# The order of the work before attention group 0 in a fused embedding, latent attention and MoE kernel

### What does this kernel compute?

```python
h = emb[tokens] + pos                                 # (4, 512, 256)
q, k, v = heads(layernorm(h) @ c_attn_w.T + c_attn_b) # 16 heads of 16
q_lat = rope(q @ q2l_w.T + q2l_b)                     # 32 per head
k_lat = rope(k @ kv2l_w.T + kv2l_b)
v_lat = v @ kv2l_w.T + kv2l_b
att = softmax(causal((q_lat @ wqk_w.T + wqk_b) @ k_lat.T * 32 ** -0.5))
y = (att @ v_lat) @ l2o_w.T + l2o_b
h = h + heads_joined(y) @ cproj_w.T + cproj_b
out = h + moe(layernorm(h))                           # 16 experts, 4 chosen, 2 shared
```

### What does the change do?

Ahead of group 0 the order of the pieces is new: the row work of sequence 1 and the bias rows of both sequences go behind the work on stacks and maxima, the first k stack is loaded ahead of the low part of the q latents, the value rows go between the maximum tiles of group 0, and rope half 3, the statistics and the normalisation of sequence 1 go behind the transpose of the maxima. Group 0's q transfers are issued by ScalarE instead of SyncE. The product of value weights runs on TensorE ahead of the first q latents, in another PSUM bank, and its split is a piece of its own (fold_split). Semaphores that covered several loads are split, so that a wait names the load it needs.

```diff
     pieces = [("embed", 0), *both("stats", "norm1", 0), ("fold_qk", 0), ("xnorm", "norm1", 0), ("fold_qk", 1),
-              ("fold_qk", 2), ("fold_qk", 3), ("xT", 0, 0), ("latent_biases",), ("xT", 0, 1), ("fold_values",),
-              ("embed", 1), *both("bias", 0)]
-    pieces += [*both("rope", 0), *both("rope_sum", 0), *both("rope_parts", 0), *both("rope", 1), ("latq", 0),
-               ("latq_lo", 0), ("qload", 0), *both("rope_sum", 1), *both("rope_parts", 1), ("kload", 0), ("kload", 1),
-               *both("rope", 2), *both("rope_sum", 2), ("latq", 1), ("latq_lo", 1), ("qload", 1), ("fold_rest",),
-               *both("rope_parts", 2), *both("stats", "norm1", 1), *both("vproj", 0), *both("rope", 3),
-               *both("rope_sum", 3)]
+              ("fold_qk", 2), ("fold_qk", 3), ("xT", 0, 0), ("latent_biases",), ("xT", 0, 1), ("fold_values",)]
+    pieces += [*both("rope", 0), *both("rope_sum", 0), *both("rope_parts", 0), *both("rope", 1), ("fold_rest",),
+               ("latq", 0), *both("rope_sum", 1), *both("rope_parts", 1), ("kload", 0), ("latq_lo", 0), ("qload", 0),
+               ("fold_split",), *both("rope", 2), ("latq", 1), ("latq_lo", 1), ("kload", 1), ("qload", 1),
+               *both("rope_sum", 2), *both("rope_parts", 2), ("embed", 1)]
     pieces += spread_over([("max", 0, u) for u in range(NMX)] + [("maxT", 0)],
-                          [(0.40, ("rope_parts", 3, 0)), (0.45, ("rope_parts", 3, 1)), (0.68, ("xnorm", "norm1", 1)),
-                           (0.85, ("bias", 1, 0)), (0.90, ("bias", 1, 1)), (0.90, ("embed", 2))])
+                          [(0.20, ("vproj", 0, 0)), (0.50, ("vproj", 0, 1))])
+    pieces += [*both("rope", 3), *both("stats", "norm1", 1), *both("rope_sum", 3), *both("rope_parts", 3),
+               ("xnorm", "norm1", 1), *both("bias", 0), *both("bias", 1), ("embed", 2)]
...
-            for dst, name in ((consts[:], "consts"), (rope_cos[:], "rope_cos"), (rope_sin[:], "rope_sin")):
-                sp.dma_start(dst, io[name]).then_inc(const_in, 16)
-            sp.dma_start(lat32[:], io["lat32"]).then_inc(consts_in, 16)
+            sp.dma_start(consts[:], io["consts"]).then_inc(const_in, 16)
+            for dst, name in ((rope_cos[:], "rope_cos"), (rope_sin[:], "rope_sin")):
+                sp.dma_start(dst, io[name]).then_inc(tables_in, 16)
+            sp.dma_start(lat32[:], io["lat32"]).then_inc(lat_in, 16)
             sp.dma_start(raw_rest, io["raw_rest"]).then_inc(raw_in, 16)
-            sp.dma_start(masks[:], io["masks"]).then_inc(consts_in, 16)
+            sp.dma_start(masks[:], io["masks"]).then_inc(masks_in, 16)
...
+        def q_parts(eng, dma, g):
+
+            stack = qstack[g % NSTACK]
+            eng.wait_ge(latq_hi, g + 1)
+            for row in (0, L):
+                dma(stack[row:row + L, :, :].bitcast(F32),
+                    qlat[g % 2][0][:].bitcast(F32)).then_inc(q_in[g % NSTACK], 16)
+            eng.wait_ge(latq_lo, g + 1)
+            dma(stack[2 * L:3 * L, :, :].bitcast(F32), qlat[g % 2][1][:].bitcast(F32)).then_inc(q_in[g % NSTACK], 16)
+
         def sp_qload(sp, g):
-
-            stack = qstack[g % NSTACK]
             if g >= NSTACK:
                 sp.wait_ge(st_mm, ST_UNITS * (g - NSTACK + 1))
-            sp.wait_ge(latq_hi, g + 1)
-            for row in (0, L):
-                sp.dma_start(stack[row:row + L, :, :].bitcast(F32),
-                             qlat[g % 2][0][:].bitcast(F32)).then_inc(q_in[g % NSTACK], 16)
-            sp.wait_ge(latq_lo, g + 1)
-            sp.dma_start(stack[2 * L:3 * L, :, :].bitcast(F32),
-                         qlat[g % 2][1][:].bitcast(F32)).then_inc(q_in[g % NSTACK], 16)
+            if g >= 1:
+                q_parts(sp, sp.dma_start, g)
+
+        def act_qload(act, g):
+            if g == 0:
+                q_parts(act, nc.scalar.dma_start, g)
...
         def pe_fold_values(pe):
-            pe.wait_ge(consts_in, 32)
+            pe.wait_ge(lat_in, 16)
             pe.wait_ge(bias_ready, 1)
             nc.tensor.matmul(pv_bank[:, 0:P], lat32[:, 0:P], lat32[:, P:2 * P], start=True,
                              stop=True).then_inc(m_mm, 1)
         def pe_fold_rest(pe):
             pe.wait_ge(raw_in, 16)
             pe.wait_ge(m_ready, 1)
+            pe.wait_ge(fold_hi, 1)
+            pe.wait_ge(fold_lo, 1)
             for c in range(NC):
                 for hf in range(2):
-                    mm = nc.tensor.matmul(fold_banks[4][:, c * C + hf * P:c * C + (hf + 1) * P],
+                    mm = nc.tensor.matmul(fold_banks[0][:, c * C + hf * P:c * C + (hf + 1) * P],
                                           raw_vrows[:, hf, c * P:(c + 1) * P], l2o_kv2l, start=True, stop=True)
...
                 wait_k_stack(pe, g)
                 if g == 0:
-                    pe.wait_ge(fold_hi, 5)
-                    pe.wait_ge(fold_lo, 5)
+                    pe.wait_ge(masks_in, 16)
+                    pe.wait_ge(fold_hi, 4)
+                    pe.wait_ge(fold_lo, 4)
...
             if g == 0:
                 pe.wait_ge(minus_ready, len(kstack))
+                pe.wait_ge(fold_hi, 5)
+                pe.wait_ge(fold_lo, 5)
...
-        def act_fold_rest(act):
+        def act_fold_split(act):
             nc.scalar.copy(wcp[0][:].rearrange("p g c -> p (g c)"), raw_wcp).then_inc(raw_hi, 1)
             act.wait_ge(fold_mm, 6)
-            nc.scalar.copy(folded(0, 4), fold_banks[4][:]).then_inc(fold_hi, 1)
+            nc.scalar.copy(folded(0, 4), fold_banks[0][:]).then_inc(fold_hi, 1)
...
         def dve_rope(dve, u, s):
             if u == 0 and s == 0:
+                dve.wait_ge(tables_in, 32)
                 dve.wait_ge(bias_ready, 1)
```

More of the change, by code:

```diff
@@ L328, in build_program @@
         fold_banks = banks[2:7]
-        tok_in, raw_qk_in, raw_in, consts_in = sem("tok_in"), sem("raw_qk_in"), sem("raw_in"), sem("consts_in")
-        const_in = sem("const_in")
+        tok_in, raw_qk_in, raw_in, masks_in = sem("tok_in"), sem("raw_qk_in"), sem("raw_in"), sem("masks_in")
+        const_in, tables_in, lat_in = sem("const_in"), sem("tables_in"), sem("lat_in")
         pos_in, ident_in = sem("pos_in"), sem("ident_in")
@@ L534, in pool_bias @@
             if b == 0:
-                pool.wait_ge(const_in, 48)
+                pool.wait_ge(const_in, 16)
             pool.wait_ge(xn_ready, NT * (norms.index(("norm1", b)) + 1))
@@ L580, in pe_setup @@
                 mm.then_inc(fold_mm, 1)
-            pe.wait_ge(const_in, 48)
+            pe.wait_ge(const_in, 16)
             for k in range(8):
@@ L792, in act_latq @@
             if g == 0:
-                act.wait_ge(const_in, 48)
+                act.wait_ge(const_in, 16)
             if g >= 2:
@@ L855, in dve_latent_biases @@
         def dve_latent_biases(dve):
-            dve.wait_ge(const_in, 48)
+            dve.wait_ge(const_in, 16)
             dve.wait_ge(fold_mm, 5)
@@ L870, in dve_fold_values, with dve_fold_split @@
                                     ALU.subtract).then_inc(raw_lo, 1)
-        def dve_fold_rest(dve):
+        def dve_fold_split(dve):
             dve.wait_ge(raw_hi, 2)
@@ L877, in dve_fold_rest @@
             dve.wait_ge(fold_hi, 5)
-            nc.vector.tensor_tensor(folded(1, 4), fold_banks[4][:], folded(0, 4).bitcast(F32),
+            nc.vector.tensor_tensor(folded(1, 4), fold_banks[0][:], folded(0, 4).bitcast(F32),
                                     ALU.subtract).then_inc(fold_lo, 1)
@@ L1509, in build_program @@
                        gate_up=pe_gate_up, hidden=pe_hidden, down=pe_down),
-            "act": dict(fold_qk=act_fold_qk, fold_values=act_fold_values, fold_rest=act_fold_rest, xT=act_xT,
+            "act": dict(qload=act_qload, fold_qk=act_fold_qk, fold_values=act_fold_values, fold_split=act_fold_split, xT=act_xT,
                         rope_parts=act_rope_parts, latq=act_latq, score=act_score, pv_out=act_pv_out, yT=act_yT,
@@ L1514, in build_program @@
             "dve": dict(embed=dve_embed, fold_qk=dve_fold_qk, latent_biases=dve_latent_biases,
-                        fold_values=dve_fold_values, rope_sum=dve_rope_sum, fold_rest=dve_fold_rest, stats=dve_stats,
+                        fold_values=dve_fold_values, rope_sum=dve_rope_sum, fold_split=dve_fold_split, stats=dve_stats,
                         xnorm=dve_xnorm, xT=dve_xT, rope=dve_rope, rope_parts=dve_rope_parts, latq_lo=dve_latq_lo,
```

### What did one profiled run look like?

One profiled execution on the slowest core, in us unless ns is written; L12 is line 12 of the kernel. 1 busy time (PEld: TensorE's weight loads), 2 busy tenths in 40 slices (PEclk: granted clock), 3 DMA queues, 4 the chain that ended last, 5 costly groups with the idle time before them and its releaser, 6 DMA issues.

```text
span 640.6 us, 11630 instructions
## 1 busy us (share of the span) xinstructions
PE 534.6 (83%) x3814; PEld 427.3 (67%) x3814; DVE 416.2 (65%) x913; ACT 272.6 (43%) x529; POOL 262.1 (41%) x253
## 2 busy tenths in 40 slices
PE   4668999989999799999977976678899999999600
PEld 3456666656776577766754745668899999999600
DVE  6776665766769867696765644627755457775642
ACT  2121345434553444544523555444566556555200
POOL 6824341361313504233077425310576043641673
PEclk9787799989999999999979768968999999999955
DMA  7368869787696894969768544213698577984342
GB/s 236 102 87 111 106 130 175 142 146 130 84 182 123 143 165 66 183 116 165 100 158 236 200 157 124 96 46 120 212 289 269 173 214 220 287 254 146 110 127 78
DMA packets 71896, 99.36 MB, mean 155 GB/s; under 512 B 8320, under 2 KB 51872, under 8 KB 71840
## 3 DMA queue, kind: packets, MB, share of 16 engines
q1 hardware_dynamic: 62336, 72.66, 53.5%
q0 software_dynamic: 6912, 18.88, 9.7%
q10 hardware_dynamic: 2592, 7.08, 3.1%
HBM read 35.55 MB, written 37.75 MB: 114 GB/s over the span
## 4 chain that ended last, share of the span: by engine, by line
PE 57%; DVE 19%; POOL 7%; issue 7%; DMA 6%; ACT 3%; SPq 1%; ACTq 0%; POOLq 0%; DVEq 0%
PE bank L1379 13%; PE bank L1438 6%; PE bank L668 5%; PE bank L689 5%; PE bank L638 5%; PE bank L725 4%; PE bank L650 4%; DVE rowmax L951 4%; PE bank L706 4%; PE bank L1310 3%; DVE prod L932 3%; POOL xg_dram L1281 2%; DMA qstack<-rowmaxT 2%; PE bank L1399 2%; PE bank L670 2%
## 5 line engine op out<-in xcount | busy, mean ns | idle before, releaser
L951 DVE TENSOR_REDUCE rowmax<-bank 128x1 f32<-128x512 f32 (+3 forms) x176 | 108.3, 636 | 57.0 <-PE bank L670 56.5
L805 ACT ACTIVATE probs<-bank 128x512 f32<-128x512 f32 x160 | 93.2, 598 | 98.5 <-PE bank L691 96.9
L1379 PE MATMUL bank<-wall,xb_hi 128*128 (+1 forms) x512 | 99.6, 292 | 7.4 <-issue 7.2
L689 PE MATMUL bank<-qstack,kstack 97*128 97x512 f32 (+3 forms) x256 | 90.7, 406 | 10.6 <-DMA qstack<-rowmaxT 8.6
L543 POOL TENSOR_TENSOR prod<-prod 128x512 f32<-128x512 f32 x28 | 35.2, 1277 | 149.6 <-DVE prod L932 149.6
L668 PE MATMUL bank<-kstack,qstack 96*128 96x512 f32 (+3 forms) x256 | 93.3, 410 | 3.5 <-DVE rowmax L951 3.1
L1281 POOL DMA_INDIRECT xg_dram<-xrow,slot x64 | 62.9, 983 | 67.5 <-DVE slot L1246 48.7
L1379 PEld LDWEIGHTS bank<-wall,xb_hi 128*128 128x128 f32 x512 | 82.4, 197 | 10.2 <-issue 9.6
L1379 PE MATMUL bank<-wall,xb_lo 128*128 (+1 forms) x256 | 74.0, 289 | 0.0
L668 PEld LDWEIGHTS bank<-kstack,qstack 96*128 96x128 f32 x256 | 53.4, 211 | 20.8 <-DVE rowmax L951 14.3
L1393 DVE TENSOR_TENSOR hs<-bank,hs 128x256 f32<-128x256 f32 x64 | 27.1, 423 | 61.9 <-ACT hs L1388 61.8
(11 more groups left out here) (177 smaller groups left out, 1168.1 us busy)
## 6 DMA issues: line engine op xcount, KB each, us to landing
xg_dram<-zrow SPq DMA_DIRECT2D x48, 256.0 KB, 9.1
xg<-xg_dram SPq DMA_DIRECT2D x48, 256.0 KB, 3.1
y_dram<-ysb SPq DMA_DIRECT2D x48, 256.0 KB, 2.9
qstack<-qlat_hi SPq DMA_DIRECT2D x32, 256.0 KB, 7.3
kstack<-krope_hi SPq DMA_DIRECT2D x64, 128.0 KB, 5.0
wraw<-in_experts ACTq DMA_DIRECT2D x18, 384.0 KB, 6.2
qstack<-qlat_lo SPq DMA_DIRECT2D x16, 256.0 KB, 9.4
kstack<-krope_lo SPq DMA_DIRECT2D x32, 128.0 KB, 4.6
```

What stands on the lines that cost most here:

```text
L689: nc.tensor.matmul(bank[:, col:col + T - P * j], kstack[g % NSTACK][:, h, j * P:(j + 1) * P], qstack[g % NSTACK][:, h, j * P:T], start=Tru ...
L805: nc.scalar.activation(probs[:, k % P_SLOTS, :], st_banks[k % 3][:], ACT.Exp, scale=SCORE_SCALE).then_inc(st_exp, 1)
L951: nc.vector.tensor_reduce(rowmax[:, h0:h0 + heads, i], mx_banks[k % 2][:, 0:heads * width].rearrange("p (h w) -> p h w", h=heads), AX_X, A ...
L1379: mm = nc.tensor.matmul(bank[:, k * GU:(k + 1) * GU], lhs, moving(n, k, first, offsets), start=(j == 0), stop=(j == len(terms) - 1))
```

### How fast was the old version?

| what | value |
|---|---|
| time, median of 3 runs | 647.09 us (644.23 to 647.85) |
| time of the profiled execution | 642.55 us |
| its span | 640.6 us |
| mean granted TensorE clock | 0.907 of full speed |
| PE, DVE, ACT, POOL busy | 83%, 65%, 43%, 41% of the span |
| rope product on DVE, 128x512, four to a half | 0.74 to 0.75 us each |
| statistics of sequence 1 on DVE, then its root on POOL | 1.39 and 0.36 us, then 0.23 and 1.05 us |
| PE busy from 65.1 to 90.0 us | 24.79 of 24.90 us |

### What happened to the run time?

Run time went up by 1.7%.

The changed kernel takes 657.41 us (median of 6 runs, 653.11 to 658.37), the kernel before 646.19 us: ratio 1.0168, 95% interval 1.0126 to 1.021. It is slower by about 11 us, where no clear change was forecast. The two profiled executions, 653.11 and 642.55 us, differ by 10.6 us. Every ratio here is the one on record, of fast runs against runs of the kernel before that were taken beside them (median 645.57 us beside the experiments), and not the quotient of two medians.

The account below looks back on a forecast made before the run. The prediction took the start of the first score tile as the bound, TensorE being nearly always busy afterwards. The transpose's 6.6 us advance less 5.6 us given back left about 1 us gained: 646 us, range 641 to 651 us.

Parts of the forecast that it names:

- the advance of the transpose of group 0's maxima: On TensorE, the transpose of group 0's maxima was to move from 65.10 to about 58.5 us, 6.6 us sooner.
- the price of what follows it: Between transpose and first score: rope half, statistics, root, normalisation, reduction and tile on VectorE, 10.5 us, giving back 5.6 us.
- the early gain: Before the first stack transfers: rope sums lose about 2.2 us, low parts 1.0, mask wait 0.7; transfers start 3.5 us sooner.
- transfers set the first maximum: Group 0's stack transfers need about 12 us at 125 GB/s on any queue; first maximum at about 47.5 us.
- the stretch of the maxima: Group 0's maximum tiles: value rows between them cost 2.8 us more, less the 1.37 us normalisation that leaves.
- rope half 3: Behind the transpose: about 3.2 us for the rope matmuls' lead and product, 1.4 us for the second products.
- the way to slower: Rope matmuls at half clock (+2.4 us) and late third k half before group maxima (+3 us): about 651 us; slower 0.23.
- the late k transfers: Third k half, made later on POOL, puts its transfers and zero stores before the next row of maxima: +3 us.
- the normalisation: On VectorE behind the transpose, after statistics and POOL's root, ahead of group 1's third maximum tile: 1.4 us.
- The rival that fell: Follow-up theory B: the third k half's later transfers and zero stores hold up groups 1 and 2; no chance given.
- The gain that was expected: At the first score tile: 6.6 us advance less 5.6 us given back, about 1 us or 0.2%; faster 0.30.

### Why the prediction of no clear change was wrong

The prediction was 646 us with a range of 641 to 651 us; the changed kernel took 657.41 us. Its outline held: the start of the first score tile sets the end, the work before the maxima gets faster, and the work put behind the transpose of the maxima gives that back. What failed were the sizes of two terms: the advance of the transpose of group 0's maxima (called the transpose here), forecast at 6.6 us and measured at 3.0 us, and the price of what follows it, forecast at 10.5 us and measured at 16.75 us. The forecast put the first score at about 69.0 us; it started at 78.85 us.

**The main cause.** In the changed kernel rope half 3 (rotated keys of eight heads), the statistics and the normalisation of the second sequence stand on VectorE between the last maximum of group 0 and the first of group 1. TensorE's list has the third maximum tile of group 1 ahead of the first score of group 0, so TensorE waits 8.0 us for VectorE, and the first score follows the transpose in 16.75 us instead of 4.68 us. With only these three pieces put back ahead of the transpose the distance is 4.69 us again and the kernel takes 643.33 us, 0.9997 of the kernel before (0.996 to 1.0033).

**Right: the early gain.** The forecast took 2.2 us off the first rope sums once POOL's row work was gone. They fell from 3.46 to 1.29 us. The first k transfer was issued at 34.67 us instead of 40.29 us, the first q transfer at 32.86 us instead of 36.79 us.

**Right: transfers set the first maximum.** The forecast said that 125 GB/s binds whichever queue is used. The changed kernel moved 126 GB/s over two queues, and its first maximum tile started 0.1 us after group 0's last k transfer had landed. The first maximum came at 48.50 us, forecast 47.5 us.

**Mis-sized: the stretch of the maxima.** The forecast gave 11 us from the first maximum to the transpose, with 2.8 us of them for the value rows. It took 13.6 us. TensorE ran at half clock when the tiles began behind its idle time: the granted clock from 47.57 to 58.20 us was 0.51. The value matmuls took twice 2.67 us, and VectorE stood idle 2.53 and 2.57 us beside them. So about 0.2 of 5.3 us were hidden behind VectorE, where the forecast hid 1.8 of 4.6 us: 5.1 us of idle time instead of 2.8 us. With the value rows ahead of the tiles the stretch took 9.3 us (47.49 to 56.81 us), and the first score came 6.3 us sooner. Part of this term is chance and differs between executions: with only POOL held back behind the transpose, so that the order up to it is the same, the clock was full from about 54 us and the stretch took 12.0 us.

**Mis-sized: rope half 3.** The forecast gave 4.6 us from the transpose to the end of its products, and named half clock only as the way to slower (+2.4 us). The granted clock from 62.30 to 68.40 us was 0.51, almost all of it at 1.2 GHz; the twelve matmuls took 5.34 us and the products ended at 69.24 us, 7.1 us after the transpose. The kernel before had a clock of 0.50 in its own 65.0 to 69.3 us, just behind its transpose, so this was there to be read. The forecast's own case for slower priced half clock at 2.4 us, about what it cost; the late k transfers, the other part of that case, cost TensorE no wait.

**Mis-sized: the normalisation.** It was put at 1.4 us, in the case for slower too, and took 5.08 us, because POOL's sums and low parts of the same rope half ran beside it. With POOL held back until the normalisation was done it took 1.38 us, and TensorE's wait fell from 8.0 to 4.6 us. That kernel took 652.42 us, ratio 1.0126 (1.0078 to 1.0174), an interval that overlaps that of the changed kernel.

The terms add up: first maximum 1.0 us late, its stretch 2.6 us long, rope half 3 2.5 us and the normalisation 3.7 us too dear make 9.8 us; the first score came 9.85 us later than forecast.

**The rival that fell.** Later transfers of the third k half into its stack (the operand tile of a group) do not make the loss: with the statistics and the normalisation back ahead and rope half 3 still behind, the kernel took 649.23 us, ratio 1.006 (1.0018 to 1.0102), and TensorE waited for no stack transfer from 68 to 105 us, although the third k half's went out 7.5 us later than in the kernel before. Its first score came 0.2 us later than in the kernel before and the maxima of group 1 2.8 us later, of which 1.5 us are a wait through ScalarE's list: the next q latents stand behind the conversion of the late half.

**The gain that was expected.** Even with the three pieces back ahead, the edits that remain made no difference that can be measured, although that kernel's first score in the trace is 1.7 us sooner than in the kernel before.

### What carries over to other kernels?

Work moved out of a wait must land in another idle stretch: here VectorE stood idle 5.9 us ahead of the first maximum, and the pieces were put behind it, where the next stage needed VectorE. Follow each in-order engine list from the new place to the next piece another engine waits for, and price every item at the clock and beside the neighbours it will have there. Price row work on VectorE with what POOL does at that moment.

### What did the runs show of the hardware?

POOL and VectorE can take turns by whole instructions. In the changed kernel four normalisation operations of 128x256 took 5.08 us, 1.27 us each, beside POOL's two-operand operations of 128x512; with POOL's sums held back they took 1.38 us. The timeline of POOL there:

```profile
72.29 2.53 POOL L550 TENSOR_TENSOR prod<-prod 128x512 f32<-128x512 f32 x2
74.78 2.58 POOL L557 TENSOR_TENSOR krope_lo<-prod,krope_hi 128x512 fp32r<-128x512 f32 x2
```

Four POOL instructions of about 1.27 us cover the same time: each VectorE operation lasts as long as one of POOL's. The Trainium skill, SBUF — State Buffer, section "Who interferes with whom", says that the two engines share a port pair held for a whole instruction, and counts tensor_scalar among the operations that can need it, when their operands meet certain conditions, and tensor_reduce among those that never do. The trace agrees with both: the normalisation is a tensor_scalar, and the two maxima at 77.43 us took 1.27 us beside POOL's bias rows, against 1.36 us for the two at 48.50 us with POOL idle. These maxima read PSUM banks, so no run here shows it for a reduction of data in SBUF.

TensorE, idle from 41.0 to 47.6 us, came back at half clock and kept it until about 58.2 us, though it was busy for 10.29 of these 10.63 us. With only POOL held back later on, the same order of work had it at full clock from about 54 us. Rope matmuls of 512 columns started 0.43 us apart in the later half-clock stretch, against 0.23 us at full clock.
